# A selective scan in units of 4 states by 32 channels, its input products made token-major

## What was changed

A step now covers 32 channels by 4 states on the 128 partitions, and 512 tokens: 128 steps, in 4 chunks of 256 channels by 512 tokens. `dt * x` is made channel-major, turned by TensorE, scaled by B with tokens on the partitions (B is then one scalar per partition), in pieces of 256 columns by ScalarE (9 of 16) and GpSimd (7 of 16), and turned back by TensorE into PSUM, where the recurrence reads it. `dt` goes through DRAM to be repeated for the four states; C's rows are repeated by DMA. GpSimd makes 6 of 8 products with C and VectorE 2 of 8. The sums over states go to 32-column tiles of TensorE, four side by side. The recurrence of the second half of the tokens starts from the saved last column of the first. The feed-forward is left with two of four channel blocks for the second half of the tokens.

```diff
+QS, GC = 4, 32
...
-    def setup(self, nc):
-        nc.gpsimd.memset(self.exponent[:, :], -0.5).then_inc(self.exponent_set, 1)
...
+                quarter = lambda s: const.ident[:, s * GC:(s + 1) * GC]
+                nc.gpsimd.tensor_tensor(const.sel[:, :], quarter(0), quarter(1), ALU.add).then_inc(sel_steps, 1)
+                for s in range(2, QS):
+                    pool.wait_ge(sel_steps, s - 1)
+                    nc.gpsimd.tensor_tensor(const.sel[:, :], const.sel[:, :], quarter(s), ALU.add).then_inc(sel_steps, 1)
...
-                    for c in range(begun if h == 0 else 0, KB):
+                    for c in range(begun, KB):
...
-    STEPS = DB * NS
...
-    NDEC, NU, NST, NGB = 2, 3, 3, 3
...
+    CH = 2 * P
+    GU = CH // GC
+    CHUNKS, QUADS = 4, NS // QS
+    UNITS = GU * QUADS
+    STEPS, JOBS = CHUNKS * UNITS, 2 * CHUNKS
+    SPREADS = CHUNKS * QUADS
+    NI, ND, NH, NHC, NY = 3, 3, 8, 8, 2
+    SAVE = 4
+    DVE_WEIGHS = (2, 5)
+    ACT_SCALES = (0, 2, 4, 6, 8, 10, 12, 14, 15)
+    POOL_SCALES = tuple(i for i in range(HT * QS) if i not in ACT_SCALES)
+    JOB_AT = {2: 0, 3: 11, 4: 30, 5: 41, 6: 57, 7: 68}
+    BC_AT, MIX_AT, LATE_AT = 26, 86, 108
+    ADD_AT = (97, 105)
+    chunk_of, quad_of, member_of = (lambda n: n // UNITS), (lambda n: n % UNITS // GU), (lambda n: n % GU)
+    span_of = lambda k: slice(k // 2 * HALF, (k // 2 + 1) * HALF)
+    block_of = lambda i: 2 * (i // 2 % 2) + i % 2
+    slot_of = lambda n: chunk_of(n) % 2 * GU + member_of(n)
+    on_dve = lambda n: member_of(n) in DVE_WEIGHS
...
+            def spread_dt(i):
+                k, d, cols = i // 2, block_of(i), span_of(i // 2)
+                first = k % 2 * GU + i % 2 * 4
+                sp.wait_ge(dt_ready, i + 1)
+                if i == 0:
+                    for g in range(4):
+                        for s in range(QS):
+                            sp.dma_start(dtq[s * GC:(s + 1) * GC, first + g, :], dt[g * GC:(g + 1) * GC, 0, :])\
+                                .then_inc(dt_first[g], 16)
+                    return
+                rows = slice(d * P, (d + 1) * P)
+                sp.dma_start(dt_rows[rows, cols], dt[:, i % 4, :]).then_inc(dt_stored, 16)
+                sp.wait_ge(dt_stored, 16 * i)
+                if k >= 2:
+                    sp.wait_ge(decay_ready, (k - 2) * UNITS + (QUADS - 1) * GU + 4 * (i % 2) + 4)
+                for s in range(QS):
+                    sp.dma_start(dtq[s * GC:(s + 1) * GC, first:first + 4, :],
+                                 dt_rows[rows, cols].rearrange("(g c) t -> c g t", c=GC)).then_inc(dt_loaded[i % 4], 16)
+            spread_dt(0)
+            spread_c(0)
...
-                nc.gpsimd.tensor_tensor(ins[:, n % NU, :], dtx[:, d % NDX, :], bb[:, s, :], ALU.mult).then_inc(in_ready, 1)
...
+            def scale(m, b, item, first):
+                k, t, s = m // QUADS, item // QS, m % QUADS * QS + item % QS
+                cols = slice(0, GU) if b is None else slice(4 * b, 4 * b + 4)
+                if first:
+                    pool.wait_ge(dtxT_ready, 2 * k + (2 if b is None else b + 1))
+                    pool.wait_ge(bT_ready, k // 2 + 1)
+                    if m >= 2:
+                        pool.wait_ge(in_ready, GU * (m - 1))
+                nc.gpsimd.tensor_scalar(inT[:, m % 2, t, cols, item % QS, :], dtxT[:, k % 2, t, cols, :],
+                                        bT[:, k // 2 * HT + t, s:s + 1], None, ALU.mult).then_inc(pool_scaled, 1)
+            def weigh(n):
+                pool.wait_ge(scanned, n + 1)
+                if n % (2 * UNITS) == 0:
+                    pool.wait_ge(c_loaded, 16 * QS * (n // (2 * UNITS) + 1))
+                if n >= NHC:
+                    pool.wait_ge(summed, (n - NHC) // 4 + 1)
+                nc.gpsimd.tensor_tensor(hc[n % NHC][:, :], h[:, n % NH, :], cq[:, quad_of(n), span_of(chunk_of(n))],
+                                        ALU.mult).then_inc(pool_weighed, 1)
+            pool.wait_ge(norm.transposed, 2 * CB)
+            for b in range(2):
+                times(b)
+                for item in POOL_SCALES:
+                    scale(0, b, item, item == POOL_SCALES[0])
+            for n in range(STEPS + 1):
+                if n > 0 and not on_dve(n - 1):
+                    weigh(n - 1)
+                for m, b, item, first in scales_at(n, POOL_SCALES):
+                    scale(m, b, item, first)
+                for i, at in JOB_AT.items():
+                    if n == at + 11:
+                        times(i)
...
+            def recur(n):
+                dve.wait_ge(in_ready, n + 1)
+                dve.wait_ge(decay_ready, n + 1)
...
+                nc.vector.tensor_tensor_scan(h[:, n % NH, :], decays[n % ND][:, :], bank(psI, n % NI), initial,
+                                             ALU.mult, ALU.add).then_inc(scanned, 1)
+            def weigh(n):
+                dve.wait_ge(scanned, n + 1)
+                dve.wait_ge(c_copied, n // GU + 1)
+                if n >= NHC:
+                    dve.wait_ge(summed, (n - NHC) // 4 + 1)
+                nc.vector.tensor_tensor(hc[n % NHC][:, :], h[:, n % NH, :], psC[:, :], ALU.mult).then_inc(dve_weighed, 1)
...
-            def recur(n):
-                dve.wait_ge(decay_ready, n + 1)
-                if n == 0:
-                    dve.wait_ge(in_first, 1)
-                else:
-                    dve.wait_ge(in_ready, n)
-                if n >= NST:
-                    dve.wait_ge(hc_ready, n - NST + 1)
-                nc.vector.tensor_tensor_scan(h[:, n % NST, :], decays[n % NDEC][:, :], ins[:, n % NU, :],
-                                             0.0, ALU.mult, ALU.add).then_inc(scanned, 1)
-            def weigh(n):
-                dve.wait_ge(c_wide, n + 1)
-                dve.wait_ge(scanned, n + 1)
-                if n >= NGB:
-                    dve.wait_ge(summed, 2 * (n - NGB + 1))
-                nc.vector.tensor_tensor(hc[:, n % NGB, :], h[:, n % NST, :], wide[:, :], ALU.mult).then_inc(hc_ready, 1)
...
+            def keep_turned(i):
+                k, b = i // 2, i % 2
+                act.wait_ge(dtx_turned, i + 1)
+                if k >= 2:
+                    act.wait_ge(pool_scaled, scale_count(QUADS * (k - 1) - 1, None, len(POOL_SCALES)))
+                nc.scalar.activation(dtxT[:, k % 2, :, 4 * b:4 * b + 4, :],
+                                     turn_bank(i).rearrange("p (t g c) -> p t g c", t=HT, c=GC), ACT.Copy).then_inc(dtxT_ready, 1)
...
+                nc.scalar.activation(inT[:, m % 2, t, cols, item % QS, :], dtxT[:, k % 2, t, cols, :], ACT.Identity,
+                                     scale=bT[:, k // 2 * HT + t, s:s + 1]).then_inc(act_scaled, 1)
...
             def decay(n):
-                d, s = n // NS, n % NS
-                if s == 0:
-                    act.wait_ge(dt_ready, done(d))
-                if n >= NDEC:
-                    act.wait_ge(scanned, n - NDEC + 1)
-                nc.scalar.activation(decays[n % NDEC][:, :], dt[:, d, :], ACT.Exp, scale=const.a[:, d, s:s + 1])\
-                    .then_inc(decay_ready, 1)
...
+                i, member = 2 * chunk_of(n) + member_of(n) // 4, member_of(n)
+                if quad_of(n) == 0 and i == 0:
+                    act.wait_ge(dt_first[member], 16 * QS)
+                elif quad_of(n) == 0:
+                    act.wait_ge(dt_loaded[i % 4], 16 * QS * (2 if i > 4 else 1))
+                if n >= ND:
+                    act.wait_ge(scanned, n - ND + 1)
+                group = 4 * block_of(i) + member % 4
+                nc.scalar.activation(decays[n % ND][:, :], dtq[:, slot_of(n), :], ACT.Exp,
+                                     scale=const.a[:, group, quad_of(n):quad_of(n) + 1]).then_inc(decay_ready, 1)
...
-                    mm = nc.tensor.matmul(wide[:, cols], const.pick[rows, n % NS, :], c[rows, :], start=True, stop=True)
-                mm.then_inc(c_wide, 1)
-            def add(n):
-                d, s = n // NS, n % NS
-                pe.wait_ge(hc_ready, n + 1)
-                if n == 0:
-                    pe.wait_ge(soft_steps, soft_count(1, 2))
-                for half, (cols, _) in enumerate(halves):
-                    if s == 0 and d > 0:
-                        pe.wait_ge(skipped, 2 * (d - 1) + half + 1)
-                    nc.tensor.matmul(psY[:, cols], const.ident[:, :], hc[:, n % NGB, cols], start=s == 0,
-                                     stop=s == NS - 1).then_inc(summed, 1)
...
+            def turn(i):
+                pe.wait_ge(dtx_ready, i + 1)
+                if i == 0:
+                    pe.wait_ge(bT_ready, 1)
+                for t in range(HT):
+                    tr = nc.tensor.transpose(turn_bank(i)[:, t * P:(t + 1) * P], dtx[:, i % 2, t * P:(t + 1) * P],
+                                             const.ident[:, :])
+                tr.then_inc(dtx_turned, 1)
+            def spread(n):
+                m, member = n // GU, member_of(n)
```

(202 more changed lines are left out.)

511 lines of the change are left out of this document (216 added, 295 removed).

## What the kernel has to compute

```python
x_inner = x @ x_proj_w.T
xc = silu(causal_depthwise_conv(x_inner, conv_w, taps=4) + conv_b)
B = x @ B_proj_w.T                          # [tokens, 16]
C = x @ C_proj_w.T
delta = softplus(x @ dt_proj_w.T + dt_proj_b)
A = -exp(A_log)                             # [512, 16]
def step(h, inp):                           # h: [512, 16]
    x_t, dt, B_t, C_t = inp
    h = exp(dt[:, :, None] * A[None]) * h + dt[:, :, None] * B_t[:, None, :] * x_t[:, :, None]
    y_t = einsum('bds,bs->bd', h, C_t) + D[None, :] * x_t
    return (h, y_t)
return y @ out_proj_w.T
```

## Where the time went without the edit

| | before |
|---|---|
| time, median of 2 runs | 648.44 us (646.91 to 649.98) |
| the profiled execution | 650.58 us, its span on the slowest core 648.8 us |
| spans of the 8 cores | 639.3 to 648.8 us |
| mean granted TensorE clock, by core | 0.836 to 0.877 |
| VectorE, TensorE, GpSimd, ScalarE busy | 82%, 78%, 43%, 43% |
| first recurrence starts, last one starts | 342.1 us, 598.7 us |
| VectorE's recurrences, even and odd steps | 72.8 us and 101.8 us |
| VectorE's products with C | 76.1 us |
| GpSimd's input products, 63 of 128x1024 | 167.5 us, 2672 ns each |
| ScalarE's activation of 128x512 f32 (attention) | 621 ns |
| last feed-forward's first norm statistics start | 610.3 us |

### One profiled run, no edit

One profiled execution on the slowest core, in us unless ns is written; L12 is line 12 of the kernel. 1 busy time (PEld: TensorE's weight loads), 2 busy tenths in 40 slices (PEclk: granted clock), 3 DMA queues, 4 the chain that ended last, 5 costly groups with the idle time before them and its releaser, 6 DMA issues. The chain is left out here.

```text
span 648.8 us, 5340 instructions; the slowest of 8 cores (639.3 to 648.8 us)
## 1 busy us (share of the span) xinstructions
PE 505.7 (78%) x1774; PEld 172.7 (27%) x1788; DVE 530.4 (82%) x478; ACT 280.3 (43%) x421; POOL 281.4 (43%) x184
## 2 busy tenths in 40 slices
PE   1393599999999999878695787877768676776957
PEld 0241012222222222153431222222222222222623
DVE  5955967777778882396669999999999999999566
ACT  1131056667667779605165442434324532222023
POOL 4631270002201200034127759666684999663052
PEclk9986568888889999976686687889978999889969
DMA  8127472220201000000029400000000000000001
GB/s 223 22 76 187 145 190 57 67 58 12 65 20 51 21 12 16 9 0 0 0 60 315 155 0 1 0 1 1 1 0 1 0 0 1 1 0 0 1 0 65
DMA packets 25563, 29.68 MB, mean 46 GB/s; under 512 B 7888, under 2 KB 21104, under 8 KB 25152
## 3 DMA queue, kind: packets, MB, share of 16 engines
q1 hardware_dynamic: 25536, 29.35, 16.5%
HBM read 21.99 MB, written 5.41 MB: 42 GB/s over the span
## 5 line engine op out<-in xcount | busy, mean ns | idle before, releaser
L1073 POOL TENSOR_TENSOR scan_in<-scan_dtx,scan_b 128x1024 f32<-128x1024 f32 x63 | 167.5, 2672 | 64.9 <-DVE scan_h L1141 58.5
L527 DVE TENSOR_REDUCE attn_maxima<-attn_p 128x1 f32<-128x1024 f32 x128 | 149.9, 1217 | 39.5 <-PE attn_p L691 38.9
L613 ACT ACTIVATE attn_probs<-attn_p 128x512 f32<-128x512 f32 x256 | 133.1, 621 | 75.6 <-PE attn_p L703 53.4
L1339 PE MATMUL scan_y_sum<-scan_hc,const_ident 128*128 128x512 f32 x256 | 150.5, 718 | 1.0 <-DVE y L1157 1.0
L1141 DVE TENSOR_TENSOR_SCAN scan_h<-scan_decay_odd,scan_in 128x1024 f32<-128x1024 f32 x32 | 101.8, 3182 | 0.5 <-POOL scan_in L1073 0.2
L1327 PE MATMUL scan_c_wide<-scan_c,const_pick 48*128 48x512 bf16 x128 | 27.6, 428 | 67.7 <-DVE scan_hc L1150 64.9
L1244 ACT ACTIVATE scan_decay_odd<-y,const_a 128x1024 f32<-128x1024 f32 x32 | 36.7, 1148 | 94.6 <-DVE scan_h L1141 94.6
L1150 DVE TENSOR_TENSOR scan_hc<-scan_h,scan_c_wide 128x1024 f32<-128x1024 f32 x64 | 76.1, 1189 | 0.5 <-PE scan_c_wide L1327 0.5
L717 PE MATMUL attn_p<-attn_probs,attn_v 128*32 128x512 f32 x512 | 75.4, 664 | 0.9 <-ACT attn_probs L613 0.8
L689 PE MATMUL attn_p<-attn_k,attn_q_lo 64*128 64x512 bf16 x128 | 58.3, 457 | 19.4 <-DVE attn_maxima L527 11.1
L1141 DVE TENSOR_TENSOR_SCAN scan_h<-scan_decay,scan_in 128x1024 f32<-128x1024 f32 x32 | 72.8, 2276 | 0.1
(11 more groups left out here) (170 smaller groups left out, 580.4 us busy)
## 6 DMA issues: line engine op xcount, KB each, us to landing
scan_b<-b_rows SPq DMA_DIRECT2D x3, 2048.0 KB, 17.6
qk_parts<-attn_parts SPq DMA_DIRECT2D x16, 256.0 KB
attn_q_lo<-qk_parts SPq DMA_DIRECT2D x24, 128.0 KB, 3.2
attn_q_hi<-qk_parts SPq DMA_DIRECT2D x24, 128.0 KB, 4.0
attn_k<-qk_parts SPq DMA_DIRECT2D x24, 128.0 KB, 5.3
scan_b<-b_rows SPq DMA_DIRECT2D x4, 512.0 KB, 5.7
const_x<-x SPq DMA_DIRECT2D x2, 512.0 KB, 6.7
out<-const_x SPq DMA_DIRECT2D x4, 256.0 KB, 2.2
```

The lines of the kernel that those rows point to most:

```text
L527: nc.vector.tensor_reduce(maxima[i][:, c:c + 1], psM[m % 2][:, :], AX.X, ALU.max, negate=True)\
L613: nc.scalar.activation(probs[s % 2][:, h, :], psT[BANK[GH * s + h]], ACT.Exp, scale=SCALE)\
L1073: nc.gpsimd.tensor_tensor(ins[:, n % NU, :], dtx[:, d % NDX, :], bb[:, s, :], ALU.mult).then_inc(in_ready, 1)
L1339: nc.tensor.matmul(psY[:, cols], const.ident[:, :], hc[:, n % NGB, cols], start=s == 0, stop=s == NS - 1).then_inc(summed, 1)
```

## Forecast, written ahead of the run

The prediction took VectorE to bound the scan before and TensorE after, with steps of 230 us. From 648 us it took 31 us for the steps and 5 us at the end, giving 612 us, range 588 to 642 us.

## Timing with the edit

Run time went down by 2.4%.

| | before | after |
|---|---|---|
| time, median | 648.96 us (10 runs) | 634.23 us (11 runs, 629.1 to 635.5) |
| ratio to before, 95% interval | | 0.9762 (0.9725 to 0.9799) |
| slowest core's span in the trace | 648.8 us | 632.4 us |
| first recurrence starts | 342.1 us | 345.7 us |
| first recurrence to the end of the last step | 261.8 us | 243.3 us |

The kernel became 2.4% faster, where 5.6% had been forecast. The last step is taken to end at 603.9 us before, with VectorE's last product with C, and at 589.0 us after, with VectorE's last recurrence. In the traces the difference of 16.4 us is 18.5 us less in the steps, 3.6 us more ahead of them and 1.5 us less behind them.

The account below looks back on a forecast made before the run.

Parts of the forecast that it names:

- GpSimd to 165 us: In the scan's steps: GpSimd's load comes to about 165 us, given without parts.
- TensorE takes over as the bound: In the scan's steps: at a clock near 0.9 TensorE needs 225 to 235 us and becomes the bound.
- Transposes: TensorE's 512 transposes in the steps, at 0.22 to 0.24 us each, were to take some 115 us.
- the rest: TensorE's projections, turns and mixing in the steps were to take another 60 us.
- The 230 us forecast for the steps: The scan's steps were to take 230 us, 31 us saved.
- ScalarE, put at 195 us: In the steps: ScalarE, at 0.62 us for 512 columns, comes to about 195 us.
- VectorE's 205 us instead of 261 us: VectorE in the steps: recurrences 150 us, 32 products 20 us, convolution, dt, gating and skip some 35 us.
- the fast rate: VectorE's recurrences, with input in PSUM, were all to go at about 1.17 us for 512 columns, 150 us.
- Cheap sums in 32-column tiles: TensorE's sums over states: if 32-column tiles overlap as in attention, 256 records take 38 us.
- about when it did: Start of the scan: the first recurrence should start about when it did before the change.
- About 5 us: Last feed-forward: it loses mixing of the first half and half of the rest, so about 5 us go.

## Review

### Why the prediction was wrong

**The main cause.** The forecast was 612 us and the kernel took 634.2 us. GpSimd, which the forecast put at 165 us, well under the 230 us of the steps, was busy 230.5 of the 243.3 us of the steps, and 197.7 of the 198 us in their middle. With one of eight products with C moved from VectorE to GpSimd, GpSimd's load rose by 19.6 us and the steps by 19.4 us; with one moved the other way, the kernel took 623.2 us. With GpSimd's scale written as multiply and add zero, which brought a 128x256 one from 936 to 480 ns, the steps took 219.8 us, less than GpSimd's 230.5 us of load had allowed, and the ratio to the kernel before was 0.936 where it had been 0.976 (on another chip, with more clock).

**The step that failed: "GpSimd to 165 us".** This term was mis-sized. It was given without its parts and without a row. The products with C took 1.28 us each, 96 of them 122.6 us, and `dt * x` 10.2 us. That leaves 32 of the 165 us for 140 scales, 0.23 us each, but 84 scales of 256 columns (0.94 us) and 56 of 128 columns (0.61 us) took 110.8 us. In all that is 244 us, of which some 7 us lie outside the steps. Most of the gap is the form of the scale: in the form that also adds zero the total is 192 us, still 27 us above the forecast. The price of the products could be had beforehand: GpSimd's 128x1024 ones took 2.67 us in the kernel before, so 96 of 128x512 would be 128 us. For the scale the trace of the kernel before had one of 128x128 at 370 ns; but it belonged to the form that also adds.

**"TensorE takes over as the bound", at 225 to 235 us.** This step failed too. Transposes took 93.7 us (forecast 115), sums 45.6 us (38), the rest 54 us (60), and since these overlap in part, TensorE was busy 174 of 243 us in all, at a granted clock of 0.80. With its work unchanged and the clock within 0.01, the steps moved by 10 us down and 19 us up with GpSimd's load. The 230 us forecast for the steps were TensorE's sum, so that they lie within 13 us of the measured 243.3 us is luck: one engine was put some 55 us too high, and another, put 65 us too low, was the bound. ScalarE, put at 195 us, was busy 184.5 us.

**VectorE's 205 us instead of 261 us.** Right: it was busy 202 us in the steps. All recurrences went at the fast rate, 1.19 to 1.28 us for 512 columns, beside a GpSimd busy nearly all the time, where before those with all operands in SBUF had taken 2.28 to 4.36 us for 1024 and those with one in PSUM 2.28 us. By the Trainium skill's "SBUF — State Buffer", section "Who interferes with whom", a VectorE instruction with two SBUF inputs contends with a GpSimd instruction that reads SBUF, and one with at most one such input does not. The two traces agree with that.

**Cheap sums in 32-column tiles.** Right: 256 records in 45.6 us, against 150.5 us for as many full-width ones, though one record by itself lasted 794 ns: on average more than four overlapped. The Trainium skill's "TensorEngine Tiling (Array Packing)", section "Key Properties", has different tiles load and multiply in parallel; the rows agree.

**The first recurrence "about when it did".** It came 3.6 us later, and behind it lay a pause that was not in the sum at all. C's rows waited in the DMA queue behind sixteen small copies of `dt`, ScalarE stood 10.8 us for them and VectorE 12.5 us for ScalarE. With C's rows ahead in the queue and nothing else changed, the kernel took 626.5 us, 8 us less; in the trace the steps then ended 3.7 us sooner.

**"About 5 us" at the end.** It was 1.5 us, or 2.8 us if the steps are taken to end with the last product with C in both kernels. The work did shrink, from 32 records of the later products to 16, but they took 6.57 us against 7.07 us, at a granted clock of 0.61 against 1.00. TensorE had stood 3.8 us for GpSimd's last product just before, and the clock granted in the first 3.3 us of these products was 0.50. On the eight cores they took 5.2 to 6.6 us. In two kernels with the cheap scale, which differ only in whether GpSimd and ScalarE write their scales in pieces of 32 or in one run, they took 5.22 and 6.62 us behind the same 3.8 us of standing, so their time also varies where no edit touches them. What pulled the clock down there was not tried.

**The account.** GpSimd's load and the pause explain the steps: 230.5 us of load and 12.8 us in which GpSimd stood, 10.0 of them in one piece in the pause. Against the forecast the steps took 13.3 us more, they began 3.6 us later, and the end gave 3.5 us less. With the cheap scale the ratio of 0.936 would be 607 us for a kernel that takes 649 us, if it carries over from one chip to the other. That is near the forecast 612 us, but with VectorE and not TensorE as the bound, so it does not confirm how the forecast was worked out.

### What to carry to other kernels

When work is moved from the bounding engine to others, each of them needs its price from a row of the same operation, form and shape, and the sum of each must be taken to the end; a term without a row is the one to doubt, also when it looks far from the bound. Then look at the row of stretches: the engine with no idle time left is the bound, and shifting one unit of work to it and from it shows the slope. A constant that is loaded once can still hold up the first step, if its DMA stands behind small copies and its first reader stands ahead of the critical work in an engine's program.

### What the runs showed of the hardware that was not expected

- GpSimd's `tensor_scalar` with one scalar per partition costs about twice as much with a multiply alone as with multiply and add 0.0, in the same place and layout: 936 against 480 ns for 128x256 f32, 606 against 376 ns for 128x128. From the two sizes that is 2.6 ns for each further column against 0.8 ns ((936 - 606) / 128 and (480 - 376) / 128). Whether the output lies in pieces of 32 or in one run changed nothing. The Trainium skill's "GPSIMD Engine Reference", section "4.1 Engine selection", calls one-input operations on GpSimd roughly line-rate; the form with two operations, at 0.8 ns for each further column, agrees with that here, the form with one, at 2.6 ns, does not, and there the measurement decides.
- The sixteen DMA issues of one small copy each took the queue 10.0 us, 0.63 us each.
- VectorE's recurrence took 1264 ns with a carried initial value from SBUF (second half of the tokens) and 1204 ns with zero (first half).
- A GpSimd product of 128x512 took 1.28 us and VectorE's, with one operand in PSUM, 0.66 us: one moved product relieves GpSimd by twice what it costs VectorE.
